# Graph attention followed by a routed feed-forward block: the shared expert and the residual leave the experts' weights and become matmuls of their own

## Chip, cores and metric

One NeuronCore of a Trainium2 chip runs the whole program. The metric is the device time of one execution in microseconds (us). The kernel is written in Bass: each engine (TensorE, called PE here; VectorE, DVE; ScalarE, ACT; GpSimd, POOL) and the queue of SyncE (SP), which issues the DMAs, has an instruction stream of its own, and semaphores order them.

## What is computed

```python
x = x + gnn(layernorm(x), h_neigh, adj, ...)      # 512 nodes x 128, 8 heads, mask from adj
flat = layernorm(x)                               # 512 tokens x 128
h = relu(flat @ Wi.T + bi)                        # 512 x 256
for l in range(2):
    shared = h @ Ws[l].T + bs[l]                  # one shared expert
    routed = sum over e of where(route == e, h @ Wr[l, e].T + br[l, e], 0)   # 16 experts
    h = relu(shared + routed + h)                 # "+ h": the residual
x = x + h @ Wo.T + bo
```

Each group of 8 tokens has one expert of the 16. All arithmetic is float32, or two parts (a high and a low one) of the float32r type.

## The kernel before

**Attention, up to about 60 us.** Scores of 8 heads are computed twice, once by rows for the maxima (DVE reads them from PSUM) and once by columns for the exponentials (ACT). PE works through an order written out by hand, in 16 steps (`s`), and after the twelfth of them it waits for `past_ready`, a table that DVE makes in `routing()` (L577 to L596). That function's first instruction is `key_r` (L580). DVE comes to it after the last maxima.

**Routing.** Tokens are sorted by expert: `slot` is each token's place in the sorted order. `gather` and `scatter` are 0/1 matrices of 512 x 512, made by POOL (L417, L430) and used by PE for sorting and unsorting. In the sorted order each window of 128 tokens (`t`, four of them) overlaps only some experts, and 16 + 4 - 1 = 19 pairs of expert and window do for any routing. Which window a pair has is read at run time.

**Norm and first layer.** DVE makes `z`, the normed rows, in four tiles (L517). ACT writes the high part of each (L480), DVE the low part `z_part[:, 1, c, :]` by a subtraction of two tiles in SBUF (L654). PE sorts with four matmuls of the high and four of the low parts (L896), each waiting for its tile. `zT_part` is copied in two parts (L483, L657), six matmuls with `wi_part` follow (L904, L907), and ACT and DVE write `hT[0]`, the hidden state with features on partitions (L486, L661).

**The pairs.** For each pair, DVE builds `picked` (L688): the window of `hT[l]` with the tokens of other experts set to zero. PE multiplies it by the expert's weights in `w[l]` in two float32 matmuls of 128 columns of tokens by 256 outputs (`add_pair`, L886), which accumulate in the window's bank. `picked` has three buffers, so DVE can be up to three pairs ahead. A window is complete after pair 16 + t; ACT applies the relu, PE transposes the result (`turn_window`, L872), and DVE copies it to `hT[1]` (L670). After the second layer PE unsorts.

**Shared expert and residual.** Every token is in exactly one expert, so the kernel adds `Ws + I` into the weights of every expert. POOL first adds the identity to `ws` (L400). Then `add_shared` (L402 to L409) goes through the weights of a layer in four parts of four experts, 128 x 2048 float32 each, waits for the part's DMA and adds `ws` to it in place. PE waits for `w_ready[l]`, which these additions set (L880).

POOL's stream, in order: fills, the mask, `x_bo` (L394), `ws + I`, three parts of layer 0, `slot_d` and `gather` (after `slot_ready`), the fourth part of layer 0, `rstd` (L421, after DVE's variance), four parts of layer 1, `x2_bo` (L425), `scatter`. The weights come by eight DMAs of 1 MB each, four of layer 0 during attention and four of layer 1 after the last scores.

Of the kernel before, what the change touches and what calls it, by code (L numbers as in the profile page):

```python
# [7 lines left out]
ALU = mybir.AluOpType  # L8
# [6 lines left out]
P = 128  # L15
N = 512
D = 128
C = N // P
# [5 lines left out]
HID = 256  # L24
KH = HID // P
L = 2
E = 16
# [24 lines left out]
WPARTS = 4  # L52
# [48 lines left out]
def gnn_ffn_kernel(nc, x, early, middle, late, adj, adjT, route_tok, route_row, br, bs, wr, out):  # L101
    with ExitStack() as ctx:
        def sb(name, shape, dt=F32):
            return ctx.enter_context(nc.sbuf_tensor(name, shape, dt))

        def sem(name):
            return ctx.enter_context(nc.semaphore(name))
# [23 lines left out]
        hT = [sb("hT0", [P, KH, N])]  # L131
# [48 lines left out]
        w = [sb("w1", [P, E * KH * HID])]  # L180
# [11 lines left out]
        def e_(name):  # L192
            a, b = EARLY[name]
            return ea[:, a:b]
# [5 lines left out]
        def l_(name):  # L200
            a, b = LATE[name]
            return la[:, a:b]

        ident = e_("ident")
        ws = l_("ws").rearrange("p (l k h) -> p l k h", l=L, k=KH)
# [3 lines left out]
        def window_of(engine, i):  # L209

            return nc.values_load(window[0:1, i:i + 1], engines=(engine,), min_val=max(0, i - E + 1),
                                  max_val=min(i, C - 1),
                                  skip_runtime_bounds_check_because="a pair's number is its expert plus its window")
# [12 lines left out]
        w_in = [[sem(f"w{l}_{n}_in") for n in range(WPARTS)] for l in range(L)]  # L226
# [54 lines left out]
        slot_r_psum = sem("slot_r_psum")  # L281
        slot_r_ready = sem("slot_r_ready")
        scatter_ready = sem("scatter_ready")
        w_ready = [sem(f"w{l}_ready") for l in range(L)]
        bias_ready = sem("bias_ready")
        zT_psum = sem("zT_psum")
        zT_high = sem("zT_high")
# [8 lines left out]
        hT_ready = sem("hT_ready")  # L296
# [74 lines left out]
        @block.gpsimd  # L371
        def _(pool):
            steps = [0]

            def link(ins):
                steps[0] += 1
                ins.then_inc(pool_step, 1)
                pool.wait_ge(pool_step, steps[0])

            link(nc.gpsimd.memset(half[:], -0.5))  # L380
            nc.gpsimd.memset(k_stack[0:SROWS, :, :].bitcast(F32), -1.0).then_inc(stack_rows, 1)
            pool.wait_ge(var_ready, 1)
            nc.gpsimd.tensor_tensor(rstd[:], var_eps[:], half[:], ALU.pow).then_inc(rstd_ready, 1)  # L383
            nc.gpsimd.memset(q_stack[0:SROWS, :, :].bitcast(F32), 0.0).then_inc(stack_rows, 1)
            pool.wait_ge(early_in, 16)
            nc.gpsimd.tensor_copy(ident_b[:], ident).then_inc(ident_b_ready, 1)
            pool.wait_ge(adjT_in, 16)
            for a in range(C):
                nc.gpsimd.tensor_scalar(maskT[:, a, :], adjT_i[:, a, :], 0.0, NEG,  # L389
                                        ALU.is_equal, ALU.mult).then_inc(maskT_ready, 1)  # L390
            pool.wait_ge(late_in, 16)
            pool.wait_ge(x_in, 16)
            for c in range(C):
                ins = nc.gpsimd.tensor_tensor(x_bo[:, c, :], xs[:, c, :], l_("bo"), ALU.add)  # L394
            ins.then_inc(x_bo_ready, 1)

            for l in range(L):
                for k in range(KH):
                    cols = slice(k * P, (k + 1) * P)
                    link(nc.gpsimd.tensor_tensor(ws[:, l, k, cols], ws[:, l, k, cols], ident, ALU.add))  # L400

            def add_shared(l, parts=range(WPARTS)):  # L402

                part = E // WPARTS
                for n in parts:
                    pool.wait_ge(w_in[l][n], 16)
                    at = w[l][:].rearrange("p (n e c) -> p n e c", n=WPARTS, e=part)[:, WPARTS - 1 - n]
                    shared = ws[:, l].rearrange("p k h -> p (k h)").unsqueeze(1).to_broadcast([P, part, KH * HID])
                    nc.gpsimd.tensor_tensor(at, at, shared, ALU.add).then_inc(w_ready[l], 1)  # L409

            add_shared(0, range(WPARTS - 1))
            pool.wait_ge(slot_ready, 1)
            for c in range(C):
                ins = nc.gpsimd.tensor_scalar(slot_d[:, c, :], ident, slot[:, c:c + 1], None, ALU.mult)
            ins.then_inc(slot_d_ready, 1)
            for c in range(C):
                ins = nc.gpsimd.tensor_scalar(gather[:, c, :], l_("iota"), slot[:, c:c + 1], None, ALU.is_equal)  # L417
            ins.then_inc(gather_ready, 1)
            add_shared(0, range(WPARTS - 1, WPARTS))
            pool.wait_ge(var_ready, 2)  # L420
            nc.gpsimd.tensor_tensor(rstd[:], var_eps[:], half[:], ALU.pow).then_inc(rstd_ready, 1)  # L421
            add_shared(1)
            pool.wait_ge(x2_ready, 1)
            for c in range(C):
                ins = nc.gpsimd.tensor_tensor(x2_bo[:, c, :], x2[:, c, :], l_("fbo"), ALU.add)  # L425
            ins.then_inc(x2_bo_ready, 1)
            pool.wait_ge(slot_r_ready, 1)
            for c in range(C):
                a = LATE["row_no"][0] + c
                ins = nc.gpsimd.tensor_scalar(scatter[:, c, :], slot_r[:], la[:, a:a + 1], None, ALU.is_equal)  # L430
            ins.then_inc(scatter_ready, 1)
# [278 lines left out]
        def _(pe):  # L710
            def mm(o, a, b, start=True, stop=True, pos=None):
                return nc.tensor.matmul(o, a, b, start=start, stop=stop, skip_group_check=True, tile_position=pos)  # L712
# [12 lines left out]
            for c in range(C):  # L725
                pe.wait_ge(xn_ready, c + 1)
                ins = nc.tensor.transpose(ps[:, 0, c * P:(c + 1) * P], xn[:, c, :], ident)  # L727
# [70 lines left out]
            def acc(l, t):  # L798
                return ps[:, ACCBANK[l] + t, :]

            def add_bias(l, t):

                for n in range(2):
                    mm(acc(l, t)[:, 0:HID], onehot[:, t * P:(t + 1) * P], bias_part[:, n, l * HID:(l + 1) * HID],
                       start=(n == 0), stop=False)
# [4 lines left out]
            at = RING.index(("unit", 2 * UNITS - 1)) + 1  # L810
# [10 lines left out]
            for s in range(STEPS + 1):  # L821
# [7 lines left out]
                at = upto  # L829
# [27 lines left out]
            for c in range(C):  # L857
                ins = nc.tensor.transpose(ps[:, 0, c * P:(c + 1) * P], on[:, c, :], ident)
# [4 lines left out]
            for c in range(C):  # L863
                ins = mm(ps[:, 1, c * P:(c + 1) * P], onT[:, c * P:(c + 1) * P], l_("wo"), start=False)
# [11 lines left out]
            def add_pair(l, i):  # L876
                n = l * PAIRS + i
                t = window_of(mybir.EngineType.PE, i)
                if i < E and i % (E // WPARTS) == 0:
                    pe.wait_ge(w_ready[l], i // (E // WPARTS) + 1)  # L880
                pe.wait_ge(picked_ready, n + 1)
                flat = ps[:, ACCBANK[l]:ACCBANK[l] + C, :].rearrange("p b n -> p (b n)")
                for k in range(KH):

                    at = ((E - 1 - i) * KH + k) * HID
                    ins = mm(flat[:, bass.ds(t * N, HID)], picked[:, n % 3, k, :],  # L886
                             w[l][:, bass.ds(t * (KH * HID) + at, HID)], start=False, stop=(k == KH - 1))
                ins.then_inc(pair_done, 1)
# [4 lines left out]
            for n in range(2):  # L893
                for c in range(C):
                    pe.wait_ge(z_low if n else z_high, c + 1)
                    ins = mm(ps[:, 0 if n else 2, :], z_part[:, n, c, :], gather[:, c, :], start=(c == 0),  # L896
                             stop=(c == C - 1))
# [17 lines left out]
            def unsort(t):  # L915

                for n in range(2):
                    pe.wait_ge(h_low if n else h_ready, t + 1 if n else (L - 1) * C + t + 1)
                    for k in range(KH):
                        ins = mm(ps[:, 4 + k, :], hs_part[:, n, t, k * P:(k + 1) * P], scatter[:, t, :],  # L920
                                 start=(t == 0 and n == 0), stop=(t == C - 1 and n == 1))
                        if t == C - 1 and n == 1:
                            ins.then_inc(unsorted_psum, 1)

            for l in range(L):
                last = l == L - 1
                for i in range(PAIRS):
                    add_pair(l, i)
                    if l == 0 and i == 0:
                        pe.wait_ge(h0_dve, 2)  # L930
                        add_bias(1, 2)
                        pe.wait_ge(h0_act, 2)
                        add_bias(1, 3)
                    if i >= LAST and not last:
                        turn_window(l, i - LAST)
                    if i == 0 and l > 0:
                        turn_window(l - 1, C - 1)
                    if i == LAST and last:
                        pe.wait_ge(scatter_ready, 1)
                    if i >= LAST and last:  # L940
                        unsort(i - LAST)
            unsort(C - 1)

            for c in range(C):
                pe.wait_ge(unsorted_act, c // 2 + 1)
                pe.wait_ge(unsorted_dve, c // 2 + 1)
                for k in range(KH):
                    n = int(c >= STORED[1].start)
                    at = (c - STORED[n].start) * D
                    ins = mm(ps[:, 6 + n, at:at + D], hT[L][:, k, c * P:(c + 1) * P], fwo[:, k, :],  # L950
                             start=(k == 0), stop=(k == KH - 1))
# [92 lines left out]
```

## Time and profile before

| | |
|---|---|
| time, median of 3 runs | 135.76 us (135.59 to 135.81) |
| span of the profiled execution, first to last instruction | 134.8 us |
| mean granted PE clock | 0.911 |
| busy: PE / PE weight loads / DVE / ACT / POOL | 104.3 / 66.1 / 88.0 / 30.4 / 74.7 us |

The profiled execution has no time of its own besides its span. The median of the runs stands 0.96 us above that span, which is what lies before the first and after the last instruction, within the spread of the runs.

In a row of a timeline the first number is the start in us, the second the time from the start of the first to the end of the last of the instructions merged in the row, then engine, line, operation and out<-in; "x4" is a count, and the brackets tell how long the engine was idle before and who ended that. L712 is PE's helper through which all its matmuls go, so they are told apart by their tiles. One float32 matmul appears as two records.

### The profile page before, as it was taken

Reading aid. Unit: us, or ns where it says so; the run is one execution under the profiler, and the core shown is the slowest. Engines: PE = TensorE matmul, PEld = TensorE weight load, DVE = VectorE, ACT = ScalarE, POOL = GpSimd, SP = SyncE. Lnnn points to the kernel's source line nnn. Section 1 sums busy time; section 2 is a strip of 40 time slices with the busy share of each in tenths; the row PEclk is TensorE's granted clock in tenths of the full one; section 3 lists DMA queues with packets and bytes.
Section 4 is the critical chain, followed back from the end, with each engine's and each line's share of the span. In section 5 each row is a group of like instructions: output and inputs, shape, how many; then the busy total and the mean of one; then the engine's idle time right before and its main releaser. Section 6 shows DMA issues by size and latency. Waiting matters only on the chain.

```text
span 134.8 us, 1543 instructions
## 1 busy us (share of the span) xinstructions
PE 104.3 (77%) x460; PEld 66.1 (49%) x464; DVE 88.0 (65%) x193; ACT 30.4 (23%) x48; POOL 74.7 (55%) x46
## 2 busy tenths in 40 slices
PE   6807998959999995988942022389999999999981
PEld 2202244525644433426520000268888888888861
DVE  4696499955775599942479999737555575456132
ACT  3021600007484375531251000020000210002210
POOL 8790029979875295999799999999000000000000
PEclk9996899996899999999997555579999999999999
DMA  4949999990804426069950000000000000000002
GB/s 120 386 107 111 167 345 153 393 324 24 304 12 117 197 51 263 0 185 428 421 216 0 0 0 0 0 0 0 2 0 5 0 0 0 0 0 5 0 0 78
DMA packets 5014, 14.87 MB, mean 110 GB/s; under 512 B 784, under 2 KB 1872, under 8 KB 3856
## 3 DMA queue, kind: packets, MB, share of 16 engines
q1 hardware_dynamic: 5008, 14.79, 35.9%
q8 instruction: 4, 0.07, 0.2%
q14 instruction: 2, 0.02, 0.0%
HBM read 13.12 MB, written 0.26 MB: 99 GB/s over the span
## 4 chain that ended last, share of the span: by engine, by line
PE 57%; DVE 23%; DMA 9%; ACT 3%; POOL 2%; issue 2%; SPq 1%; DVEq 0%
PE ps L712 55%; DVE z_part L654 12%; DMA q_stack<-m_part 4%; DMA q_stack<-q_part 3%; DVE xn L517 3%; DVE key_r L580 2%; DMA xs<-in_x 2%; DVE stats L509 1%; DVE z L517 1%; POOL rstd L383 1%; SPq L321 1%; POOL rstd L421 1%; ACT pT L466 1%; PE ps L727 1%; DVE less L585 1%
## 5 line engine op out<-in xcount | busy, mean ns | idle before, releaser
L409 POOL TENSOR_TENSOR w<-w,la 128x2048 f32<-128x2048 f32 x8 | 36.2, 4545 | 5.2 <-DMA w<-in_wr 5.1
L712 PE MATMUL ps<-w,picked 128*128 (+1 forms) x152 | 34.3, 380 | 0.6 <-DVE picked L688 0.6
L712 PEld LDWEIGHTS ps<-w,picked 128*128 128x128 f32 x152 | 28.4, 190 | 4.8 <-issue 1.0
L688 DVE SCALAR_TENSOR_TENSOR picked<-pair_r,hT 128x256 f32 (+1 forms) x38 | 16.7, 438 | 13.0 <-PE ps L712 11.5
L561 DVE CUSTOM_DVE_ANT_0 junk<-ps,mask 128x512 bf16<-128x512 f32 x32 | 20.5, 685 | 6.9 <-PE ps L712 6.9
L466 ACT ACTIVATE pT<-ps 128x1024 f32<-128x1024 f32 x16 | 16.1, 1020 | 16.2 <-PE ps L712 16.1
L654 DVE TENSOR_TENSOR z_part<-z,z_part 128x128 fp32r<-128x128 f32 x4 | 16.9, 4270 | 0.0
L712 PE MATMUL ps<-gather,z_part 128*128 128x512 f32 x8 | 4.5, 629 | 15.2 <-DVE z_part L654 13.5
L712 PE MATMUL ps<-q_stack,k_stack 96*128 96x512 f32 x32 | 13.7, 510 | 1.7 <-DMA q_stack<-m_part 1.7
L712 PE MATMUL ps<-k_stack,q_stack 96*128 96x512 f32 x32 | 13.7, 479 | 0.9 <-DMA q_stack<-q_part 0.6
L389 POOL TENSOR_SCALAR maskT<-adjT_i 128x512 bf16<-128x512 int32 x4 | 7.7, 1925 | 9.4 <-DMA adjT_i<-in_adjT 9.1
L712 PE MATMUL ps<-warm 128*128 128x512 bf16 x33 | 10.9, 436 | 1.2 <-DVE warm L520 1.2
L712 PEld LDWEIGHTS ps<-gather,z_part 128*128 128x128 f32 x8 | 1.9, 237 | 17.8 <-DVE z_part L654 15.4
L712 PE MATMUL ps<-maskT,ident_b 128*128 128x512 bf16 x29 | 9.6, 414 | 0.5 <-ACT pT L466 0.2
L712 PEld LDWEIGHTS ps<-q_stack,k_stack 96*128 96x128 f32 x32 | 6.6, 208 | 4.6 <-DMA q_stack<-m_part 2.2
L712 PE MATMUL ps<-pT,v 128*32 128x512 f32 x64 | 8.1, 601 | 0.0
L712 PEld LDWEIGHTS ps<-k_stack,q_stack 96*128 96x128 f32 x32 | 6.3, 198 | 3.6 <-DVE maxima L561 2.6
L712 PEld LDWEIGHTS ps<-warm 128*128 128x128 bf16 x34 | 3.4, 108 | 7.0 <-issue 4.0
L417 POOL TENSOR_SCALAR gather<-la,slot 128x512 fp32r<-128x512 f32 x4 | 6.7, 1693 | 0.0
L430 POOL TENSOR_SCALAR scatter<-slot_r,la 128x512 fp32r<-128x512 f32 x4 | 6.2, 1566 | 0.0
L712 PEld LDWEIGHTS ps<-maskT,ident_b 128*128 128x128 bf16 x32 | 2.0, 101 | 7.7 <-ACT pT L466 3.9
L492 ACT ACTIVATE hs<-ps 128x256 f32<-128x256 f32 x4 | 1.5, 383 | 17.4 <-PE ps L712 17.4
(108 smaller groups left out, 117.7 us busy)
## 6 DMA issues: line engine op xcount, KB each, us to landing
w<-in_wr SPq DMA_DIRECT2D x8, 1024.0 KB, 5.6
la<-in_late SPq DMA_DIRECT2D x1, 1478.0 KB, 7.6
adj_i<-in_adj SPq DMA_DIRECT2D x1, 1024.0 KB, 5.8
adjT_i<-in_adjT SPq DMA_DIRECT2D x1, 1024.0 KB, 7.4
k_stack<-k_part SPq DMA_DIRECT2D x3, 256.0 KB, 5.4
ea<-in_early SPq DMA_DIRECT2D x1, 483.0 KB, 3.6
q_stack<-q_part SPq DMA_DIRECT2D x3, 128.0 KB, 4.4
xs<-in_x SPq DMA_DIRECT2D x1, 256.0 KB, 2.9
```

The source lines that it names most:

```text
L389: nc.gpsimd.tensor_scalar(maskT[:, a, :], adjT_i[:, a, :], 0.0, NEG, ALU.is_equal, ALU.mult).then_inc(maskT_ready, 1)
L409: nc.gpsimd.tensor_tensor(at, at, shared, ALU.add).then_inc(w_ready[l], 1)
L417: ins = nc.gpsimd.tensor_scalar(gather[:, c, :], l_("iota"), slot[:, c:c + 1], None, ALU.is_equal)
L430: ins = nc.gpsimd.tensor_scalar(scatter[:, c, :], slot_r[:], la[:, a:a + 1], None, ALU.is_equal)
L466: nc.scalar.activation(pT[:, s % SLOTS, :, :], ps[:, bank:bank + 2, :], ACT.Exp, scale=DH ** -0.5).then_inc(exp_ready, 1)
L492: nc.scalar.activation(h_out, ps[:, ACCBANK[l] + t, 0:HID], ACT.Relu).then_inc(h_ready, 1)
L517: return nc.vector.tensor_scalar(dst[:, c, :], src[:, c, :], mv[:, c, 0:1], rstd[:, c:c + 1], ALU.subtract, ALU.mult)
L561: nc.vector.tensor_tensor_reduce(junk[:, n % 2, :], ps[:, BANK_OF["unit", n], :], mask[:, c, :], 1.0, FLOOR, ALU.add, ALU.max, maxima[:, p ...
L580: nc.vector.scalar_tensor_tensor(key_r[:], route_r[:], float(GR), l_("iota")[:, 0:GR], ALU.mult, ALU.add)
L654: nc.vector.tensor_tensor(z_part[:, 1, c, :], z[:, c, :], z_part[:, 0, c, :].bitcast(F32), ALU.subtract).then_inc(z_low, 1)
L688: nc.vector.scalar_tensor_tensor(picked[:, n % 3], pair_r[:, bass.ds(t * P, P)].unsqueeze(1).to_broadcast([P, KH, P]), float(i), hT[l][:, ...
L712: return nc.tensor.matmul(o, a, b, start=start, stop=stop, skip_group_check=True, tile_position=pos)
```

## The change

POOL no longer adds anything to `w`. It adds the identity to `ws` as before, and the last of these four instructions sets a new semaphore, `ws_ready`. PE waits for the DMA of each part of the weights itself. For each layer and each window PE multiplies `hT[l]` by `ws[l]` (two float32 matmuls of 128 tokens by 256 outputs) and accumulates them into the window's bank. In layer 0 all four windows come after pair 0 and the biases of layer 1. In layer 1 window `i` comes after pair `i`, ahead of the rest of that step.

```diff
-        w_ready = [sem(f"w{l}_ready") for l in range(L)]
+        ws_ready = sem("ws_ready")
...
-                    link(nc.gpsimd.tensor_tensor(ws[:, l, k, cols], ws[:, l, k, cols], ident, ALU.add))
-
-            def add_shared(l, parts=range(WPARTS)):
-
-                part = E // WPARTS
-                for n in parts:
-                    pool.wait_ge(w_in[l][n], 16)
-                    at = w[l][:].rearrange("p (n e c) -> p n e c", n=WPARTS, e=part)[:, WPARTS - 1 - n]
-                    shared = ws[:, l].rearrange("p k h -> p (k h)").unsqueeze(1).to_broadcast([P, part, KH * HID])
-                    nc.gpsimd.tensor_tensor(at, at, shared, ALU.add).then_inc(w_ready[l], 1)
-
-            add_shared(0, range(WPARTS - 1))
+                    ins = nc.gpsimd.tensor_tensor(ws[:, l, k, cols], ws[:, l, k, cols], ident, ALU.add)
+            ins.then_inc(ws_ready, 1)
+
             pool.wait_ge(slot_ready, 1)
...
             ins.then_inc(gather_ready, 1)
-            add_shared(0, range(WPARTS - 1, WPARTS))
             pool.wait_ge(var_ready, 2)
             nc.gpsimd.tensor_tensor(rstd[:], var_eps[:], half[:], ALU.pow).then_inc(rstd_ready, 1)
-            add_shared(1)
             pool.wait_ge(x2_ready, 1)
...
                 if i < E and i % (E // WPARTS) == 0:
-                    pe.wait_ge(w_ready[l], i // (E // WPARTS) + 1)
+                    pe.wait_ge(w_in[l][i // (E // WPARTS)], 16)
                 pe.wait_ge(picked_ready, n + 1)
...
+            def add_shared(l, t):
+                for k in range(KH):
+                    mm(acc(l, t)[:, 0:HID], hT[l][:, k, t * P:(t + 1) * P], ws[:, l, k, :], start=False, stop=False)
+
+            pe.wait_ge(ws_ready, 1)
             for l in range(L):
                 last = l == L - 1
                 for i in range(PAIRS):
                     add_pair(l, i)
+                    if l > 0 and i < C - 1:
+                        pe.wait_ge(hT_ready, (l - 1) * C + i + 1)
+                        add_shared(l, i)
+                    if l > 0 and i == C - 1:
+                        pe.wait_ge(hT_ready, l * C)
+                        add_shared(l, i)
                     if l == 0 and i == 0:
                         pe.wait_ge(h0_dve, 2)
                         add_bias(1, 2)
                         pe.wait_ge(h0_act, 2)
                         add_bias(1, 3)
+                        for c in range(C):
+                            add_shared(0, c)
```

## Rows read from the trace of the kernel before

**Rows 1.** The page: busy times, and the chain that ended last, by engine.

```profile
PE 104.3 (77%) x460; PEld 66.1 (49%) x464; DVE 88.0 (65%) x193; ACT 30.4 (23%) x48; POOL 74.7 (55%) x46
PE 57%; DVE 23%; DMA 9%; ACT 3%; POOL 2%; issue 2%; SPq 1%; DVEq 0%
```

**Rows 2.** The chain in order of time, 69 to 107 us: start, us, what.

```profile
69.62 16.78 DVE z_part L654 x4
...
86.44 2.94 PE ps L712 x6
...
89.41 0.85 ACT hT L486 x2
...
90.81 15.58 PE ps L712 x72
```

**Rows 3.** The timeline, 68 to 94 us: what ran on POOL, DVE and ACT.

```profile
68.19 18.05 POOL L409 TENSOR_TENSOR w<-w,la 128x2048 f32<-128x2048 f32 x4
69.54 16.85 DVE L654 TENSOR_TENSOR z_part<-z,z_part 128x128 fp32r<-128x128 f32 x4
...
69.87 0.58 ACT L481 ACTIVATE x<-ps 128x512 f32<-128x512 f32 x1
...
86.20 1.75 POOL L425 TENSOR_TENSOR x_bo<-x,la 128x128 f32<-128x128 f32 x4
...
87.28 0.69 DVE L657 CAST zT_part<-ps 128x512 fp32r<-128x512 f32 x1 [0.89 <-PE ps L712]
87.93 6.19 POOL L430 TENSOR_SCALAR scatter<-slot_r,la 128x512 fp32r<-128x512 f32 x4
```

**Rows 4.** DVE's groups by shape: line, operation, tiles, shapes, count; busy us, mean ns.

```profile
L616 DVE TENSOR_TENSOR bias<-br_s,bs_s 16x512 f32<-16x512 f32 x1 | 0.7, 670 | 0.0
...
L643 DVE TENSOR_TENSOR wi_part<-la,wi_part 128x256 fp32r<-128x256 f32 x1 | 0.4, 425 | 0.0
```

**Rows 5.** The timeline, 46 to 57 us: DVE's routing, PE's and ACT's waits.

```profile
46.27 4.54 POOL L409 TENSOR_TENSOR w<-w,la 128x2048 f32<-128x2048 f32 x1 [3.84 <-DMA w<-in_wr]
...
47.63 3.28 DVE L580 SCALAR_TENSOR_TENSOR key_r<-route_r,la 128x64 f32<-128x64 int32 x1
...
51.11 0.60 PE L795 MATMUL ps<-ea,oT 128*128 128x128 f32 x4
...
52.07 0.27 DVE L591 TENSOR_SCALAR_CACHE_REDUCE less<-route_r,la 128x64 f32<-128x64 int32 x1
...
53.31 0.47 PE L712 MATMUL ps<-past,ones_r 128*128 128x512 f32 x1 [1.60 <-DVE past L595]
...
54.72 1.94 ACT L466 ACTIVATE pT<-ps 128x1024 f32<-128x1024 f32 x2 [2.26 <-PE ps L712]
```

**Rows 6.** The timeline: PE's matmuls at the layer boundary and in the second layer.

```profile
107.52 0.38 PE L872 MATMUL ps<-ea,hs 128*128 128x128 f32 x2
...
107.74 1.03 PE L712 MATMUL ps<-w,picked 128*128 128x256 f32 x4
...
109.91 13.98 PE L712 MATMUL ps<-w,picked 128*128 x64
```

**Rows 7.** Stretches: busy us (count) of PE, PEld, DVE, ACT, POOL, then granted clock.

```profile
70.00:72.00 2.00, 0.52 (x2) 0.19 (x1) 2.00 (x1) 1.05 (x2) 2.00 (x1) 1.00 0.02 8
...
88.40:89.40 1.00, 1.00 (x4) 0.81 (x3) 0.00 (x0) 0.00 (x0) 1.00 (x1) 0.50 0.00 0
```

**Rows 8.** SP's timeline: the issues of the last five DMAs of weights.

```profile
48.76 10.90 SPq L334 DMA_DIRECT2D w<-in_wr  x5
```

**Rows 9.** The tile `w`: time from issue to landing of its DMAs.

```profile
DMA to landing us min/median/max: 4.8/5.6/12.0
```

**Rows 10.** POOL's timeline: the identity added to `ws`.

```profile
29.87 2.06 POOL L400 TENSOR_TENSOR la<-la,ea 128x128 f32<-128x128 f32 x4
```

**Rows 11.** DVE's timeline beside POOL's scatter, 90 to 94 us.

```profile
90.24 0.43 DVE L688 SCALAR_TENSOR_TENSOR picked<-pair_r,hT 128x256 f32<-128x256 f32 x1
...
92.61 0.92 DVE L688 SCALAR_TENSOR_TENSOR picked<-pair_r,hT 128x256 f32 x1
```

## The prediction

> **What bounds the kernel now.** I read the page first, for the shares of the chain that ended last: 57% PE and 23% DVE, while DVE is busy for 65% of the span and POOL for 55% [rows 1]. So most of POOL's additions are off that chain by name. The chain in order of time shows where DVE is on it: one piece of 16.78 us in the low parts `z_part` of four tiles of 128 x 128 [rows 2]. That is 4.2 us for an instruction of 128 columns. The timeline of that stretch shows why. POOL's four additions of layer 1 run from 68.19 to 86.24, and DVE's four subtractions run from 69.54 to 86.39; they step together [rows 3]. A subtraction of two SBUF tiles costs 0.425 us for 256 columns and 0.670 us for 512 with no addition of POOL's beside them [rows 4]. So each of the four waited for one of POOL's additions to end. The same shows in attention: `key_r`, 64 columns, took 3.28 us and ended when POOL's addition of 46.27 + 4.54 = 50.81 did [rows 5]. Behind it PE waited 1.60 us for `past` [rows 5]. Last, from 90.81 on, PE is never idle through the pairs: 64 records in 13.98 us are 0.216 us per record, 0.432 per float32 matmul and 0.865 per pair [rows 6].
>
> So POOL's additions cost time by holding up DVE at two places.
>
> **The sum.** Three terms; I work in the span of 134.8 us and carry the result to the median (135.76 us) unchanged.
>
> *Term 1, routing.* `key_r` then costs what the nearest row of its shape shows, 0.27 us (L591, 128 x 64 of int32) instead of 3.28, so `past` is ready about 3.0 us earlier, at about 50.2 instead of 53.2. PE comes to that wait after the transposes that end at 51.11 + 0.60 = 51.71 [rows 5]. So PE gains the 1.60 us that it waited, and 1.4 us become DVE's slack. The bounds of this term are 0 (the steps after it held by ACT's exponentials) and 1.60. ACT is idle for 2.26 us before the next exponentials, for scores that are late [rows 5], so I take 1.60.
>
> *Term 2, norm and first layer.* Without POOL's additions a low part of 128 columns costs about 0.30 us (0.425 less half of the 0.245 us by which 512 columns cost more than 256) [rows 4]. It is gated by ACT's high parts, the last of which is done when ACT goes on to copy x2, at about 69.9 [rows 3], so the last low part ends at about 70.3 in the time of the old trace instead of 86.4: 16.1 us. What is late next is PE. It has just finished the four high matmuls and now runs the four low ones back to back, about 0.22 to 0.26 us each at full clock, where before three of them had been done in the stall; that gives back 0.7 to 0.9 us. On the other side, the clock. It was 1.00 (2.4 GHz) at 70 to 72, and after a stretch in which PE had one matmul for each addition of POOL's, 4.5 us, it was 0.50 (1.2 GHz) at 88.4 to 89.4, in the six matmuls with `wi_part` [rows 7]. The piece from 86.44 to 89.39 took 2.94 us for one sorting matmul and six others [rows 2]. Without the long idle time I expect it at 2.4 GHz: seven matmuls at half price save about 7 x 0.21 = 1.5 us, less what DVE's copy (0.69 us, L657) holds [rows 3]. Step by step: low matmuls from 70.35 to about 71.45 with their latency, the copy until 72.2, the four `wi_part` matmuls with the high part meanwhile, the last ones at 72.3, ACT can start at 72.7. It started at 89.41 [rows 2]. The term is 16.7 us. Its bounds are 15.2 (the clock stays at 1.2 GHz there) and 17.0. From there to the first pair (ACT, `picked`, PE at 90.81) nothing changes.
>
> *Term 3, the new matmuls.* Two layers, four windows, two halves of the features: 16 float32 matmuls with 128 x 128 stationary and 256 columns moving, the very shape of a pair's. By the pairs 16 x 0.432 = 6.92 us [rows 6]. In layer 0 the eight stand behind pair 0. `picked` 1 to 3 are made meanwhile, PE has no gap there to fill, so 3.46 us are added in full. In layer 1 they stand in the steps where a pair (0.865) and two transposes (107.74 - 107.52 = 0.22) alternate; the four records of a pair take 1.03 us with the latency of the last, so PE is full there too [rows 6]. The waits for `hT_ready` cost nothing: the `picked` of the same pair, for which PE has waited already, needs the same copy. What is queued behind them, the transposes of window 3, is 0.9 us later, and DVE's `picked` of pair 3 with it, still before PE asks for it. The bounds of this term are 6.5 (a few tenths of PE's waits at the boundary filled) and 8.2 (a wait of 0.3 us per window of layer 1 added). I take 6.9.
>
> Removed at no gain: `w_ready` (PE now waits for DMAs). Layer 0's last DMA is issued near 49 us and layer 1's four before 60 [rows 8]; PE wants them from about 73 and from about 93 on. The largest landing time shown for them is some 12 us, so there is cover of over 10 us [rows 9]. `ws + I` ends near 32 us, some 40 us before PE's new wait for it [rows 10]. `gather` starts 3 us earlier. `x2_bo` and `scatter` move from 86.2 to 70.5, behind ACT's copy of x2 that ends at 70.45 [rows 3]: after the last low part. `scatter` would then lie at 72.3 to 78.5 and again beside the first pairs.
>
> Sum: -1.6 - 16.7 + 6.9 = -11.4 us. Span 123.4, median 135.76 - 11.4 = **124.3 us**.
>
> **One rule weighed.** In the old trace a `picked`, two SBUF inputs, beside `scatter` took 0.43 us, once 0.92 when it began with one of `scatter`'s instructions [rows 11]; so `scatter` holds DVE for half a microsecond at its start, where the additions held it to their end. The Trainium skill (page "SBUF — State Buffer", section "Who interferes with whom") says that a DVE instruction with two SBUF inputs contends with any GpSimd instruction that reads SBUF, and that the loser waits for the whole of it. By that every `picked` beside `scatter` would wait up to 1.55 us; the row speaks against so much, and this is rival B.
>
> **Rivals.**
> *A, the forecast* (124.3 us): chance 0.68.
> *B, part of the stall comes back at `scatter` or `x2_bo`.* POOL now has them where DVE makes the last low part and the first `picked`. `scatter` is 6.19 / 4 = 1.55 us per instruction [rows 3]. If DVE waits for whole ones, the first `picked` is late by up to 1.5 us; the later ones hide behind the 3.5 us of new matmuls that stand after pair 0. 125.8 us. For it: 0.92 us once; against it: 0.43 otherwise [rows 11]. Chance 0.10.
> *C, term 1 isn't there*, as attention's tail is held by something else, mainly ACT: 125.9 us. Chance 0.08.
> *D, the new matmuls cost more*, by waits in layer 1 at the upper bound of term 3, or the clock is low somewhere: 125.6 to 127 us. Chance 0.06.
> *E, more gain*: 122.8 to 123.6 us, the terms at their better bounds and a shorter attention tail. Chance 0.05.
> *F, slower.* The 4.2 us are the subtraction's own in this place (with layer 1's DMAs, the buffers), not POOL's doing. Then only terms 1 and 3 are left: 135.76 - 1.6 + 6.9 = 141.1 us. It decides from the point where the four low parts still take 11.4 us longer than 0.3 us each, which is over 3.1 us apiece. Against it stand the steps of POOL and DVE together and their common end [rows 3]. Chance 0.03.
>
> **Numbers.** The range of A with its bounds: 123.6 to 125. B, C and most of D reach to 126.8, E to 123.0. Range 123.0 to 126.8, which leaves out F, the rest of D and the edge of E, and some unknown of A, under 0.2. A measurement of this kernel tells about 0.2% from no change, 0.3 us. Faster 0.96, same 0.01, slower 0.03.
>
> **What would show it.** (1) The four low parts at 0.3 us each, and DVE off the chain there. (2) `key_r` below 0.3 us, and no wait of PE for `past`. (3) Clock 1.00 through the `wi_part` matmuls. (4) 32 new records of `ws` by `hT` at 0.216 us pitch, the pairs at 0.865 us as before. (5) `picked` beside `scatter` mostly at 0.43. (6) POOL busy 36 us less, at 38.5. The prediction fails if a low part still takes over a microsecond, or if PE idles between pairs by more than a few tenths in sum.

## The result and the profile after

The changed kernel takes 124.41 us (median of 4 runs, 123.39 to 126.76) where the kernel before takes 135.77. The ratio is 0.915, with a 95% interval of 0.910 to 0.920. The span fell from 134.8 to 123.1 us.

The execution of the changed kernel with a span of 123.1 us took 125.0 us, and some 1.9 us lie outside the span in every run that has both numbers. So the profiled execution of the kernel before took some 136.7 us, 0.9 us more than its median; the 0.96 us given ahead of the prediction set the span of one execution against the time of others.

The page of the changed kernel, busy times and the shares of the chain that ended last (they answer to [rows 1]):

```profile
PE 109.5 (89%) x492; PEld 71.3 (58%) x496; DVE 69.3 (56%) x193; ACT 30.5 (25%) x48; POOL 37.6 (31%) x38
PE 73%; DVE 9%; DMA 6%; issue 4%; ACT 3%; POOL 2%; SPq 1%; DVEq 0%
```

POOL lost 37 us of work, DVE 19 us in which it had been held rather than worked, and DVE's share of the chain went from 23% to 9%. The kernel is now bound by PE.

The chain in order of time, from the norm to the end (start, us, what; it answers to [rows 2]):

```profile
51.84 6.82 PE ps L701 x44
...
66.56 0.42 DVE z L506
...
67.01 0.32 ACT z_part L469
...
67.46 3.83 PE ps L701 x14
...
71.81 0.43 DVE picked L677
...
72.38 18.84 PE ps L701 x88
...
95.76 21.86 PE ps L701 x100
...
118.22 1.59 PE ps L701 x12
```

The 16.78 us of `z_part` on DVE are gone from it. PE's fourteen matmuls stand there in one piece.

The timeline of the same stretch (it answers to [rows 3]):

```profile
67.84 0.89 DVE L643 TENSOR_TENSOR z_part<-z,z_part 128x128 fp32r<-128x128 f32 x4
68.18 0.58 ACT L470 ACTIVATE x<-ps 128x512 f32<-128x512 f32 x1
68.83 1.72 POOL L414 TENSOR_TENSOR x_bo<-x,la 128x128 f32<-128x128 f32 x4 [2.31 <-ACT x L470]
...
70.52 6.48 POOL L419 TENSOR_SCALAR scatter<-slot_r,la 128x512 fp32r<-128x512 f32 x4
```

Four low parts in 0.89 us; the last is done at 68.73, and POOL begins `x2_bo` at 68.83. The granted clock of PE in that stretch (busy us and counts as in [rows 7], then the clock):

```profile
68.00:70.00 2.00, 2.00 (x9) 1.50 (x9) 0.94 (x5) 1.36 (x3) 1.17 (x3) 1.00 0.02 8
70.00:71.00 1.00, 1.00 (x6) 0.64 (x5) 0.49 (x1) 0.00 (x0) 1.00 (x3) 1.00 0.00 0
```

It is 1.00 where it was 0.50 before. Routing, in the timeline (it answers to [rows 5]):

```profile
47.76 0.20 DVE L569 SCALAR_TENSOR_TENSOR key_r<-route_r,la 128x64 f32<-128x64 int32 x1
...
51.24 0.60 PE L784 MATMUL ps<-ea,oT 128*128 128x128 f32 x4
...
51.60 0.47 PE L701 MATMUL ps<-past,ones_r 128*128 128x512 f32 x1
```

The bracket with PE's wait of 1.60 us is gone, and `past` starts 0.36 us after the start of the four transposes ahead of it (51.24), not 2.20 us as before (51.11 to 53.31). The new matmuls of layer 0, and then three steps of layer 1 in which pair and shared matmuls alternate (they answer to [rows 6]):

```profile
73.79 3.61 PE L701 MATMUL ps<-la,hT 128*128 128x256 f32 x16
...
97.33 1.03 PE L701 MATMUL ps<-w,picked 128*128 x4
...
98.19 1.03 PE L701 MATMUL ps<-la,hT 128*128 128x256 f32 x4
...
99.06 1.03 PE L701 MATMUL ps<-w,picked 128*128 x4
```

The starts are 0.865 us apart: the new matmuls have the pitch of a pair's, and nothing waits between them.

**How runs are compared below.** PE's granted clock during attention differs from execution to execution of every kernel here and moves the time by 1 to 7 us; the medians are of all executions, the ratios leave out the slowed ones. So beside each time stands the *tail* of the profiled execution: from the start of a piece of 18 matmuls in mid-attention (the same code in all of them) to the end of the span. It is 134.8 - 43.45 = 91.35 us before and 123.1 - 43.57 = 79.53 after.

```profile
43.45 3.53 PE ps L712 x18
```

```profile
43.57 3.53 PE ps L701 x18
```

The first row is of the kernel before, the second of the changed one. The changed kernel ran once more beside other experiments (e5) at 124.29 us with a tail of 122.2 - 42.66 = 79.54, so the tail repeats within hundredths while one execution reaches it 0.91 us sooner than the other.

### The profile page after: what moved, and what is told of

It reads as the page before. It is cut to its first block, busy times and chain, and to the rows that moved or that the text cites. A ratio compares the mean times of both kernels' runs of the same rounds, so it can differ in the third digit from the quotient of the medians.

```text
span 123.1 us, 1598 instructions
## 1 busy us (share of the span) xinstructions
PE 109.5 (89%) x492; PEld 71.3 (58%) x496; DVE 69.3 (56%) x193; ACT 30.5 (25%) x48; POOL 37.6 (31%) x38
## 4 chain that ended last, share of the span: by engine, by line
PE 73%; DVE 9%; DMA 6%; issue 4%; ACT 3%; POOL 2%; SPq 1%; DVEq 0%
PE ps L701 69%; DMA q_stack<-m_part 4%; DVE xn L506 3%; DMA xs<-in_x 2%; DVE stats L498 1%; PE ps L716 1%; PE ps L784 1%; POOL rstd L411 1%; POOL rstd L383 1%; ACT pT L455 1%; DVE junk L550 1%; PE ps L861 1%; DVE mv L501 1%; SPq L356 1%; DVE q_part L523 1%
## 5 line engine op out<-in xcount | busy, mean ns | idle before, releaser
L701 PE MATMUL ps<-w,picked 128*128 (+1 forms) x152 | 34.8, 380 | 0.6 <-DVE picked L677 0.6
L701 PE MATMUL ps<-warm 128*128 128x512 bf16 x33 | 11.5, 459 | 1.2 <-DVE warm L509 1.2
L701 PE MATMUL ps<-la,hT 128*128 128x256 f32 (+1 forms) x48 | 9.7, 346 | 0.6 <-DVE hT L689 0.6
L701 PEld LDWEIGHTS ps<-la,hT 128*128 128x128 f32 x48 | 7.9, 190 | 1.8 <-ACT hT L484 1.0
L405 POOL TENSOR_SCALAR slot_d<-ea,slot 128x128 fp32r<-128x128 f32 x4 | 2.5, 646 | 17.3 <-DVE slot L577 17.3
L481 ACT ACTIVATE hs_part<-ps 128x256 fp32r<-128x256 f32 x4 | 1.5, 384 | 20.6 <-PE ps L701 20.6
```

Of the source, the lines that this page charges most:

```text
L481: nc.scalar.activation(h_out, ps[:, ACCBANK[l] + t, 0:HID], ACT.Relu).then_inc(h_ready, 1)
```

## Experiments

### e5: the changed kernel again

No edit.

> The changed kernel once more, as the measure for the three kernels that run beside it on the same chip: 124.4 us.

Measured 124.29 us (123.9 to 129.06), ratio 0.910 (0.900 to 0.921).

### e1: the keys early, additions kept

```diff
 pair_max(1)
+keys()              # key_r and key_t, taken out of routing()
 pair_max(2)
```

> The kernel before, with only `key_r` and `key_t` (DVE, two SBUF inputs each) moved from after the last maxima to between the second and the third group of maxima, near 29 us, where DVE idles 1.68 us and no addition of POOL's is under way; the additions stay. If POOL's third addition is what held `key_r` for 3.1 us and PE's wait for `past` is what that cost: `key_r` at 0.20 us, no wait of PE for `past`, 135.8 - 1.6 = 134.2 us. If the tail of attention is held by ACT's exponentials anyway, or if `key_r` is slow by itself: 135.8 us.

Measured 134.49 us (134.10 to 137.46) beside 136.71 (135.42 to 140.41); ratio of 0.988 (0.982 to 0.995): a gain clear of the noise, of about 1.2%. Tail 135.5 - 45.19 = 90.31, which is 1.04 less than before. `key_r` is 0.53 us now, and PE's wait didn't go but shrank to 0.50 us. The timeline of this run says why:

```profile
48.22 4.56 POOL L409 TENSOR_TENSOR w<-w,la 128x2048 f32<-128x2048 f32 x1 [3.74 <-DMA w<-in_wr]
...
49.37 0.26 DVE L587 TENSOR_SCALAR_CACHE_REDUCE less<-key_r,key_t 128x64 f32<-128x64 f32 x1
...
50.28 2.54 DVE L590 TENSOR_SCALAR slot<-slot_g,la 128x4 f32<-128x4 f32 x1
```

The addition now held the next instruction that it could hold: `slot`, 4 columns, took 2.54 us instead of 0.23 and ended at 52.82, with the addition (48.22 + 4.56 = 52.78). The four `less` instructions (L587) beside the same addition were not held (0.26 us). So the cause of term 1 is right, but it lies with the addition, and moving one victim only hands the hold-up to the next.

### e2: no additions for layer 1

```diff
-            add_shared(1)
```

PE waits in layer 1 for the DMAs of the weights instead of `w_ready`.

> The kernel before without POOL's four additions for layer 1: the shared expert and the residual are left out of layer 1, and nothing takes their place. The additions of layer 0 stay, and so does the hold-up of `key_r`. If the additions hold DVE's low parts: the four low parts at 0.28 us each, clock 1.00 through the first layer's matmuls, 135.8 - 16.7 = 119.1 us. If the low parts are slow by themselves (rival F of the prediction): 135.8 us, low parts still at 4.2 us.

Measured 119.37 us (118.71 to 121.77), ratio 0.871 (0.864 to 0.878). Tail 117.5 - 42.67 = 74.83, 16.52 us less than before. The low parts in it:

```profile
L653 DVE TENSOR_TENSOR z_part<-z,z_part x4: 282/286/286, 68.7 to 69.3; 128x128 fp32r<-128x128 f32 x4
```

The columns are the least, median and greatest duration in ns. `key_r` is still held in this kernel (3.19 us on the chain). Rival F is dead: the low parts are not slow by themselves, layer 1's DMAs still run here, and taking the four additions away gives term 2: from `past` to the first pair it takes 20.77 us (52.44 to 73.21), where the kernel before takes 37.50 (53.31 to 90.81), 16.73 less. Of that 0.27 us come back in the pairs, for the reason that e9 shows.

### e3: the changed kernel without its matmuls

```diff
 def add_shared(l, t):
-    for k in range(KH):
-        mm(acc(l, t)[:, 0:HID], hT[l][:, k, t * P:(t + 1) * P], ws[:, l, k, :], start=False, stop=False)
+    pass
```

> The changed kernel without its 16 new matmuls: the shared expert and the residual are left out of both layers. If they cost PE their full length: 124.4 - 6.9 = 117.5 us (the profile of the changed kernel suggests 6.7: 117.7). If part of them filled waits of PE at the layer boundary: up to 118.4 us. Were they hidden: 124.4 us.

Measured 119.1 us (median of 117.72, 118.38, 119.81 and 121.1); the profiled execution is the one of 117.72. The two lower times agree with a full or nearly full cost, and none with hidden matmuls. Tail 115.8 - 42.74 = 73.06, so taking the 16 matmuls away gives 79.53 - 73.06 = 6.5 us of tail and not the 6.7 that the profile of the changed kernel says. The rest comes back in the pairs: from the first pair to the last twelve matmuls this kernel takes 39.43 us (71.54 to 110.97), the kernel before 39.14 (90.81 to 129.95). e9 shows the reason.

### e4: one SBUF input on POOL

Against the changed kernel; in layer 1 PE waits for `w1_ready`, not for the DMAs.

```diff
+            for n in range(WPARTS):
+                pool.wait_ge(w_in[1][n], 16)
+                at = w[1][:].rearrange("p (n m) -> p n m", n=WPARTS)[:, WPARTS - 1 - n]
+                nc.gpsimd.tensor_scalar(at, at, 1.0, None, ALU.mult).then_inc(w1_ready, 1)
             pool.wait_ge(x2_ready, 1)
```

> The changed kernel with four extra POOL instructions where the additions of layer 1 stood: each part of `w[1]`, 128 x 2048, times 1.0 in place, so one SBUF input where the additions had two; PE waits for them in layer 1. From `scatter` (1.56 us for 512 columns) each should take about 6.2 us, 25 us in all, ending near 91 us, where PE asks for them. If any POOL instruction that reads SBUF holds a DVE instruction with two SBUF inputs to its end: low parts at up to 6.2 us, about 124.4 + 22 = 146 us or more. If a POOL instruction with one input holds DVE for about half a microsecond at its start only, as `scatter` did once with `picked`: low parts below 0.8 us, 124.4 to 126 us.

Measured 130.77 us (129.73 to 131.85), ratio 0.958 (0.948 to 0.968): neither theory. POOL's and DVE's timelines in it:

```profile
65.20 5.39 POOL L416 TENSOR_SCALAR w<-w 128x2048 f32<-128x2048 f32 x1
...
75.89 5.38 POOL L416 TENSOR_SCALAR w<-w 128x2048 f32<-128x2048 f32 x1
...
66.53 3.08 DVE L648 TENSOR_TENSOR z_part<-z,z_part 128x128 fp32r<-128x128 f32 x4
...
76.11 3.72 DVE L682 SCALAR_TENSOR_TENSOR picked<-pair_r,hT 128x256 f32 x1
...
79.75 0.41 DVE L682 SCALAR_TENSOR_TENSOR picked<-pair_r,hT 128x256 f32 x1
```

The first low part took 2.47 us and the other three 0.28. It was let go at about 68.7, 3.5 us after the start of the first POOL instruction (65.20). The `picked` that met the third POOL instruction at its start took 3.72 us; less its own 0.43, it was let go 3.5 us after that instruction's start, 1.9 us ahead of its end. So a POOL instruction with one input of 2048 columns holds DVE for its first 3.5 us of 5.4, not to its end, and not for half a microsecond as `scatter` (512 columns, 1.56 us) had suggested. What POOL does in the last 1.9 us isn't shown.

### e11: the additions in sixteen pieces

```diff
-                    nc.gpsimd.tensor_tensor(at, at, shared, ALU.add).then_inc(w_ready[l], 1)
+                    for m in range(pieces):
+                        es = slice(m * part // pieces, (m + 1) * part // pieces)
+                        ins = nc.gpsimd.tensor_tensor(at[:, es], at[:, es], shared[:, es], ALU.add)
+                    ins.then_inc(w_ready[l], 1)
...
-            add_shared(1)
+            add_shared(1, pieces=4)
```

> The kernel before with each of POOL's four additions for layer 1 cut in four, 128 x 512 each (about 1.15 us), the same work in the same place. If an addition holds DVE to its own end, the four low parts take about 1.1 us each instead of 4.2, the pairs begin about 12 us earlier, and the additions that are left then hold each `picked` of the first pairs for about 1.1 us, which slows those pairs from 0.865 to about 1.6 us until the additions end near 88 us: about 129 us. If the hold-up is one of all POOL's work in sum and not of single instructions: 135.8 us, low parts at 4.2 us.

Measured 129.78 us (127.93 to 130.81) beside 135.77, ratio 0.959 (0.954 to 0.964). The additions, the low parts and the first pairs in its timeline:

```profile
66.68 21.16 POOL L411 TENSOR_TENSOR w<-w,la 128x512 f32<-128x512 f32 x16
...
68.03 5.13 DVE L657 TENSOR_TENSOR z_part<-z,z_part 128x128 fp32r<-128x128 f32 x4
...
78.97 10.35 DVE L691 SCALAR_TENSOR_TENSOR picked<-pair_r,hT 128x256 f32 x9 [0.16 <-DVE hT L664]
```

The four low parts cost 5.1 us instead of 16.8, about 1.3 us each, and the nine `picked` beside the rest 10.35 us, 1.15 each, where 0.43 is their own. An instruction of DVE is held by the one of POOL that it meets and by no more. Cut small, the additions still cost more than layer 1's matmuls: e6 below differs from this kernel only in having these in their place and takes 122.83 us.

### e6 and e7: half the change

POOL adds `ws` into layer 0's weights as before, PE multiplies in layer 1; in e7 DVE's routing also comes ahead of POOL's first addition.

```diff
-            add_shared(1)                         # e6 and e7, against the kernel before
...
+                    if l > 0 and i < C:
+                        pe.wait_ge(hT_ready, (l - 1) * C + i + 1)
+                        shared_matmuls(l, i)
...
 pair_max(1)
+routing()                                         # e7 alone
 pair_max(2)
```

> A half of the change: POOL adds `ws` into the weights of layer 0 as before (four additions, in their old places), and PE multiplies `hT[1]` by `ws` in layer 1 as in the changed kernel. If the stall of the low parts came from the additions of layer 1 and the eight matmuls of layer 0 cost their full length: the hold-up of `key_r` comes back (+1.6) and eight matmuls go (-3.5): 124.4 + 1.6 - 3.5 = 122.5 us. If additions of layer 0 hurt elsewhere too, or the matmuls were partly hidden: 124 to 126 us.

> The previous kernel with DVE's whole `routing()` moved ahead of POOL's first addition, between the second and the third group of maxima. The earlier run with only `key_r` and `key_t` moved showed the next instruction, `slot`, held in their place (2.54 us, to the end of the same addition), so all of them are moved. If nothing but that hold-up kept PE at `past`: 122.5 - 1.6 = 120.9 us, and DVE's maxima are at most a few tenths late. If the 2 us of routing work push the maxima and with them PE: 121.5 to 123 us.

e6 measured 122.83 us (122.17 to 123.69), ratio 0.900 (0.893 to 0.908), tail 120.3 - 41.90 = 78.40. e7 measured 122.08 (121.37 to 122.31), ratio 0.893 (0.885 to 0.901), and 121.80 when run again (e10, 121.56 to 127.85, ratio 0.897); tail 120.4 - 43.86 = 76.54. Against e5, e6 is 1.14 us of tail better where 1.6 - 3.46 = -1.86 was expected. Three corrections make up the difference: the hold-up of `key_r` costs 1.83 us and not 1.60 (term 1 below), the eight matmuls of layer 0 cost 3.25 and not 3.46 (term 3), and without them `scatter` costs 0.30 (e9). 1.83 - 3.25 + 0.30 is -1.12. e7's tail is 1.86 us shorter than e6's, which is the 1.83 once more. Its median is only 0.75 us less; its profiled execution reaches the tail 1.96 us later, of which 0.9 us stand already near 17 us, and the rest comes near 33 us, where routing now delays DVE's maxima.

### e8: window 0 in the gap

```diff
+                    if l == 0 and i == 0:
+                        pe.wait_ge(h0_dve, 1)
+                        pe.wait_ge(h0_act, 1)
+                        add_shared(0, 0)
                     add_pair(l, i)
...
-                        for c in range(C):
+                        for c in range(1, C):
```

> The changed kernel with the two matmuls of layer 0, window 0, moved ahead of pair 0, where PE waits 0.63 us for the first `picked` (one unit of 0.865 us of work into the gap). If PE's path is the sum of its work from there on: 124.4 - 0.6 = 123.8 us. If something else sets the pace of the first pairs: 124.4 us.

Measured 122.83 us (122.37 to 124.38) beside 124.29 for e5. The tail is the surer number: 120.5 - 41.58 = 78.92, 0.62 less than e5's, which is the gap that was filled. The medians differ by more, 1.46 us; the profiled executions reached the tail at 41.58 and 42.66 us, and the edit changes nothing ahead of it.

### e9 and e10: is it `scatter`?

```diff
             pool.wait_ge(slot_r_ready, 1)
+            pool.wait_ge(pair_done, 8)            # e9; e10 is e7 once more
```

> The half change with the early routing, and POOL waits for eight finished pairs before it makes `scatter` (needed only at the end of layer 1). In the two half-changed kernels PE waited 0.9 us for a `picked` near the fourth pair, while POOL began an instruction of `scatter`; the changed kernel has 3.5 us of new matmuls there and shows no such wait. If `scatter` holds DVE's `picked`, and it hurts only while DVE has no lead: about 0.7 us less than without this edit, 121.4 us, and no wait of PE in the pairs. If the wait has another cause: 122.1 us and the same wait.

> The half change with the early routing once more, beside the previous kernel on the same chip: 122.1 us.

e9 measured 121.57 us (121.21 to 129.06, ratio 0.896, 0.893 to 0.898), e10 121.80. That is a fifth of a microsecond, which these times don't tell from nothing. The profiles do. In e7, POOL's timeline, DVE's, and the next matmul's weights:

```profile
75.73 1.55 POOL L433 TENSOR_SCALAR scatter<-slot_r,la 128x512 fp32r<-128x512 f32 x1
...
75.84 0.85 DVE L691 SCALAR_TENSOR_TENSOR picked<-pair_r,hT 128x256 f32 x1 [0.69 <-PE ps L715]
...
77.06 0.30 PEld L715 LDWEIGHTS ps<-w,picked 128*128 128x128 f32 x2 [0.43 <-issue]
```

And all 38 `picked` of e9 (ns, least, median, greatest):

```profile
L692 DVE SCALAR_TENSOR_TENSOR picked<-pair_r,hT x38: 424/425/427, 79.1 to 115.4; 128x256 f32 x34, 128x256 f32<-128x256 f32 x4
```

None is held in e9. From the first pair to the piece of 100 matmuls it takes 20.13 us (79.72 to 99.85) and e10 20.43 (78.20 to 98.63). The tails say the same. In the chains of these two runs the piece of 18 matmuls is joined to the one ahead of it; it ends where the next piece begins, and so starts 3.53 us sooner, at 50.92 in e9 and 49.40 in e10:

```profile
54.45 0.11 PE ps L761
```

```profile
52.93 0.11 PE ps L760
```

That gives tails of 127.2 - 50.92 = 76.28 and 126.0 - 49.40 = 76.60 us, beside 76.54 for e7. (Both executions had a granted clock of 0.50 at 38 to 41 us, ahead of the tail.) So `scatter` costs a kernel without the layer-0 matmuls 0.30 us, not the 0.7 that I expected from it, and the new matmuls of layer 0 cover it in the changed kernel.

### e12: the fill behind `xn`

```diff
-            nc.gpsimd.memset(q_stack[0:SROWS, :, :].bitcast(F32), 0.0).then_inc(stack_rows, 1)
+            pool.wait_ge(xn_ready, C)
+            for heads in (slice(0, FIRST), slice(FIRST, H)):
+                nc.gpsimd.memset(q_stack[0:SROWS, heads, :].bitcast(F32), 0.0).then_inc(stack_rows, 1)
```

The other edits are those of e9; the DMA that waited for the fill now waits for both of its parts.

> The half change with the early routing and the later `scatter`, and one more hold-up of the same kind taken away, at the start of the kernel. POOL fills `q_stack` (3.51 us, it only writes) right after the first `rstd`, and the first of DVE's four `xn` instructions takes 3.5 us beside it, to the end of the fill, where the last takes 0.33. Here POOL waits for `xn` before the fill, and does it in two parts so that ACT finds the first heads' part in time. If the fill holds DVE and `xn` sets the start of attention: `xn` done 2.5 to 3.2 us earlier; the fill itself then ends near 11 us, and part of the gain is lost to the DMAs of the stacks and to PE's clock: 118.5 to 120.5 us beside 121.6. If attention's start is set by the stacks' DMAs alone: 121.6 us with `xn` at 0.3 us.

The hold-up that it takes away, in the timeline of the changed kernel:

```profile
6.37 3.51 POOL L384 MEMSET q_stack<- 96x4096 f32 x1
6.46 4.08 DVE L506 TENSOR_SCALAR xn<-xs,mv,rstd 128x128 f32<-128x128 f32 x4 [0.57 <-POOL rstd L383]
```

Measured 122.26 us (121.09 to 128.77): no gain over e9. The four `xn` do take 0.34 us each, and the chain of this run then shows what had been behind them:

```profile
9.04 7.65 DMA k_stack<-k_part
...
16.75 4.56 PE ps L718 x10
```

The DMA of the keys' stack lands at 16.7 us though it was issued earlier, and PE's first scores start at 16.79 instead of 17.68 (changed kernel). Of 2.9 us on `xn` (done at 7.66 instead of 10.54) 0.9 are left. In this execution the clock took these: PE stood idle for 4.2 us ahead of the scores, and from 18 to 22 us the granted clock is 0.56 here and 1.00 in e9:

```profile
18.00:22.00 4.00, 4.00 (x12) 1.65 (x10) 3.29 (x11) 0.00 (x0) 2.51 (x2) 0.56 1.09 241
```

```profile
18.00:22.00 4.00, 4.00 (x17) 1.87 (x15) 3.77 (x12) 0.20 (x1) 1.89 (x1) 1.00 0.79 268
```

A matmul of the first scores takes 0.99 us, in e9 0.59, and PE comes to its first matmul with `maxima` at 24.04 us, in e9 at 24.01. The tail is 125.8 - 49.54 = 76.26 us, that of e9. What the clock did in the other executions isn't shown, as they have no profile.

## Why the prediction held, and where it missed

The forecast was 124.3 us, and 124.4 was measured; forecast A held. That it held to 0.1 us is in part luck: the four executions lie between 123.39 and 126.76 us, and the tail fell by 11.82 us where 11.4 was forecast. The mechanism is the one forecast, and two of the three terms were mis-sized, both by 0.2 us to the same side. From the chains and timelines before and after, with `past` as the border of terms 1 and 2:

| term | forecast | measured | from |
|---|---|---|---|
| 1, routing | -1.60 | -1.83 | (51.60 - 43.57) - (53.31 - 43.45) |
| 2, norm and first layer | -16.7 | -16.72 | (72.38 - 51.60) - (90.81 - 53.31) |
| 3, new matmuls | +6.92 | +6.70 | (118.22 - 72.38) - (129.95 - 90.81) |

With the 0.12 us by which attention's earlier part was later, and 0.03 us behind the last matmuls, the sum is the -11.7 us of the span.

- *Term 1* is the wait that vanished, and it was under-sized: 1.83 us lie outside the bounds of 0 and 1.60. The forecast took the 1.60 us of the bracket, which count from the end that the profile gives the last transpose (51.71). A matmul that needn't wait starts before that end: `past` now starts 0.36 us after the start of the transposes, while their record lasts 0.60. The 0.24 us between are part of what a wait costs. e1 shows the cause of the term with one correction: the addition would have held any of several instructions of `routing()`, not `key_r` alone.
- *Term 2* was right, 16.72 against 16.7. Its schedule had ACT start on `hT` at 72.7 in the time of the old trace; it started at 71.08, which is 72.79 there (plus 53.31 - 51.60). From ACT's start to the first pair it took 1.30 us (72.38 - 71.08) instead of 1.40, which had been taken as unchanged. The clock stayed at 1.00, as forecast. e2 gives the cause of the term.
- *Term 3* was over-sized by 0.22 us. In layer 1 it was exact: (118.22 - 95.76) - (129.95 - 110.07) = 2.58 us for three windows, 0.86 each, and the fourth stands ahead of 95.76. So the 0.2 us went in layer 0. There PE before left 0.78 us from the start of the biases behind pair 0 to pair 1 (91.56 to 92.34) and now only 0.66 to the new matmuls (73.13 to 73.79): it had waited 0.12 us for the second `picked`. The sixteen pairs after that took 14.05 us before (92.34 to 106.39) and 13.98 now (77.24 to 91.22). The forecast had said that PE has no gap there to fill; by this much it was wrong. e9 confirms the sum: with layer 1's new matmuls alone it takes 42.59 us from the first pair to the last twelve matmuls (79.72 to 122.31), 3.45 more than the kernel before, and the changed kernel takes 45.84, another 3.25. The gaps aren't `scatter`'s, which holds no `picked` in e9; that they are waits for `picked` is read from the sums, no run shows it alone.
- *The rivals.* B, `scatter` beside the first `picked`: it does hold them (one took 0.68 us in the changed kernel), but behind the layer-0 matmuls it reaches nobody, and without them it costs 0.30 us (e9). The rule of the Trainium skill (page "SBUF — State Buffer", section "Who interferes with whom") that two SBUF inputs on DVE contend with any reading instruction of POOL's holds in kind: one-input instructions do hold DVE (e4). That the loser waits for the whole instruction agrees for POOL's two-input additions and not for its one-input ones, which let DVE go 1.9 us early of 5.4. C, D, E and F did not come.
- *What decided the size* was reading DVE's 4.2 us as POOL's time. A reader of busy shares alone would have moved 36 us of work off an engine that isn't the bound, onto the one that is, and expected +6.9.

Half the change is better than the whole: with layer 0 folded by POOL and the routing early, 121.6 to 122.1 us against 124.3 for the changed kernel, ratios to before of 0.893 to 0.897 against 0.910 to 0.915. POOL's additions for layer 0 are done before DVE's low parts need the way clear (the last one ran from 61.91 to 66.43 before, the low parts from 69.54). Those for layer 1 stood right beside them, as this kernel issues their DMAs only near the end of attention.

## What to carry to other kernels

When an instruction on VectorE takes ten times what others of its size take, look what GpSimd runs beside it and whether both end together: here it was held, not slow. Price an offload to GpSimd by whom it holds, instruction by instruction, and not by its busy time; shifting or shrinking the instruction that is held hands the hold-up to the next one. To tell what a stall is worth, remove it and look which chain ends next: here two stalls gave their full length, and a third, on the chain as well, gave nothing: behind it a DMA ended nearly as late, and in the profiled execution a lower clock took the rest.

## What the runs showed of the hardware

- A GpSimd instruction with two SBUF inputs held VectorE to its very end: low parts of 128 columns at 4.2 us beside additions of 4.5 us, 1.3 us beside additions cut to 512 columns, and a `slot` of 4 columns at 2.54 us.
- One with one SBUF input held it only for a first part: about 3.5 us of 5.4 for 2048 columns, and in `scatter`, 512 columns, about 0.5 us of 1.55 (a `picked` that began 0.11 us after it took 0.85 us instead of 0.43).
- The idle time that the timeline showed ahead of a waiting matmul was less than the wait cost: at `past` 1.60 us shown and 1.83 lost (kernel before and changed kernel), as without a wait this matmul starts 0.24 us before the recorded end of the one ahead.
- Not every VectorE instruction is held: `less`, a compare with accumulation, took 0.26 us beside an addition, and the maxima that read PSUM took 0.69 us beside additions as without.
- A GpSimd fill, which only writes, held a VectorE `xn` (one SBUF tile and two scalars per partition) for 3.2 us; behind `xn` the same fill costs it nothing (0.34 us each, e12).
